# A macaron block with linear attention: new feature arithmetic, new shares of the engines, new order of loads

### Which function is being tuned?

```python
fm = elu + 1
def attn(x):
    q, k, v = fm(x @ wq + bq), fm(x @ wk + bk), x @ wv + bv      # split into heads
    kv = einsum('bnhd,bnhe->bhde', k, v)
    z = 1 / (einsum('bnhd,bhd->bnh', q, k.sum(axis=1)) + 1e-06)
    return einsum('bnhd,bhde,bnh->bnhe', q, kv, z).reshape(B, N, D) @ wo + bo
def ffn(x):
    x_prev = concatenate([zeros, x[:, :-1, :]], axis=1)
    xr, xk = mu_r * x + (1 - mu_r) * x_prev, mu_k * x + (1 - mu_k) * x_prev
    return sigmoid(xr @ W_r.T) * (square(relu(xk @ W_k.T)) @ W_v.T)
x = x + 0.5 * ffn(layernorm(x))
x = x + attn(layernorm(x))
x = x + 0.5 * ffn(layernorm(x))
```

### What was edited?

The key features become max(min(exp(s), 1), s + 1): the bias row is made with 1 added to it, ScalarE takes exp(s + 1 - 1) from the bank, and VectorE reads the bank itself. The query features become max(exp(-relu(-s)), s + 1) in the same way. Before, the banks of k and q were free after ScalarE's reads; now they are free after VectorE's. Key sums and denominators are copied by ScalarE instead of VectorE. VectorE makes var + eps and the shift, which GpSimd made, and the tiles of the normalization are shared out anew. x's first entry is loaded in two halves on two queues, the ffn weights are loaded apart from the attention weights, and the attention weights and the bias rows follow the first five entries of x. Unit 0 is transposed a second time into a bank of its own, so that VectorE and ScalarE read different banks. The last unit is finished and stored in three parts instead of two. The lists of all engines are reordered; of these only the start is shown.

```diff
-    POOLED = (1, 10)
+    SHARES = ((0, 3), (0, 2), (2, 0), (1, 1), (2, 1))
+
+    LAST_PARTS = (slice(0, 2), slice(2, 3), slice(3, 4))
...
-    def first_act_tile(u):
-
-        return 3 if u >= 22 else 1 if u >= 14 else 2
+    def shares(u):
+
+        return SHARES[0 if u == 0 else 1 if u == 1 else 2 if u < 12 else 3 if u < 22 else 4]
+
+    def pool_tiles(u):
+        return range(0, shares(u)[0])
+
+    def dve_tiles(u):
+        return range(shares(u)[0], sum(shares(u)[:2]))
+
+    def act_tiles(u):
+        return range(sum(shares(u)[:2]), T)
...
-            for c in range(B):
+            sp.dma_start(X[:, 0, 0:T // 2, :], tiles(x[0])[:, 0:T // 2, :]).then_inc(x_loaded[0], 16)
+            sp.dma_start(X[:, 1], tiles(x[1])).then_inc(x_loaded[1], 16)
+            sp.dma_start(X[:, 2], tiles(x[2])).then_inc(x_loaded[2], 16)
+            sp.dma_start(X[:, 3], tiles(x[3])).then_inc(x_loaded[3], 16)
+            sp.dma_start(X[:, 4], tiles(x[4])).then_inc(x_loaded[4], 16)
+            sp.dma_start(W[:, WQ:, :], w[:, WQ:, :]).then_inc(att_w_loaded, 16)
+            sp.dma_start(ROW[:], rows.partition_broadcast(P)).then_inc(rows_loaded, 16)
+            for c in range(5, B):
                 sp.dma_start(X[:, c], tiles(x[c])).then_inc(x_loaded[c], 16)
...
             def rstd_of(u):
 
                 r = u % 4
-                pool.wait_ge(mean_var_ready, u + 1)
+                pool.wait_ge(var_eps_done, u + 1)
                 if u >= 4:
-                    pool.wait_ge(xn_ready, u - 3)
-                    pool.wait_ge(xn_act_ready, u - 3)
-                nc.gpsimd.tensor_scalar(var_eps[r][:], mean_var[r][:, :, 1], 1.0, LN_EPS, ALU.mult,
-                                        ALU.add).then_inc(var_eps_done, 1)
-                nc.gpsimd.tensor_scalar(neg_mean[r][:], mean_var[r][:, :, 0], -1.0, 0.0, ALU.mult, ALU.add)
-                pool.wait_ge(var_eps_done, u + 1)
+                    pool.wait_ge(shift_ready, u - 3)
+                    if dved(u - 4):
+                        pool.wait_ge(xn_ready, dved(u - 4))
+                    if acted(u - 4):
+                        pool.wait_ge(xn_act_ready, acted(u - 4))
+                    if pooled(u - 4):
+                        pool.wait_ge(xn_pool_ready, pooled(u - 4))
                 nc.gpsimd.tensor_tensor(rstd[r][:], var_eps[r][:], minus_half[:], ALU.pow).then_inc(rstd_ready, 1)
+
+            @of(unit)
+            def normalize(u):
+                r, c, mine = u % 4, u % B, pool_tiles(u)
+                if not mine:
+                    return
                 pool.wait_ge(rstd_ready, u + 1)
-                nc.gpsimd.tensor_tensor(shift[r][:], neg_mean[r][:], rstd[r][:], ALU.mult).then_inc(shift_ready, 1)
-
-            @of(lambda u: pooled(u) > pooled(u - 1))
-            def normalize(u):
-                r, c = u % 4, u % B
-                pool.wait_ge(shift_ready, u + 1)
                 if u >= 4:
                     pool.wait_ge(t_ready, u - 3)
+                    if u == 4:
+                        pool.wait_ge(t0_copied, 1)
                     if att(u - 4):
                         pool.wait_ge(gram_ps_ready, atts(u - 4))
-                nc.gpsimd.tensor_scalar(xn[r][:, 0, :], X[:, c, 0, :], rstd[r][:, 0:1], shift[r][:, 0:1],
-                                        ALU.mult, ALU.add).then_inc(xn_pool_ready, 1)
+                for t in mine:
+                    last = nc.gpsimd.tensor_scalar(xn[r][:, t, :], X[:, c, t, :], mean_var[r][:, t, 0:1],
+                                                   rstd[r][:, t:t + 1], ALU.subtract, ALU.mult)
+                last.then_inc(xn_pool_ready, 1)
...
+                nc.gpsimd.tensor_scalar(R[:], ROW[:, BK, :], 1.0, 1.0, ALU.mult, ALU.add).then_inc(bias_step, 1)
...
+            act.dma_start(X[:, 0, T // 2:T, :], tiles(x[0])[:, T // 2:T, :]).then_inc(x_half_loaded, 16)
+            act.dma_start(W[:, W_R:WQ, :], w[:, W_R:WQ, :]).then_inc(ffn_w_loaded, 16)
             act.dma_start(COL[:], columns).then_inc(columns_loaded, 16)
-            act.dma_start(W[:], weights.rearrange("(i p) d -> p i d", p=P)).then_inc(weights_loaded, 16)
-            act.dma_start(ROW[:], rows.partition_broadcast(P)).then_inc(rows_loaded, 16)
...
                     act.wait_ge(kf_ready, n - 2)
-                flat = [r[u % 2][:].rearrange("p t d -> p (t d)") for r in (ek, rk)]
-                nc.scalar.activation(flat[0], bank_k[:], ACT.Exp)
-                nc.scalar.activation(flat[1], bank_k[:], ACT.Relu).then_inc(ek_ready, 1)
+                if n == 1:
+                    act.wait_ge(feature_consts, 4)
+                nc.scalar.activation(ek[u % 2][:].rearrange("p t d -> p (t d)"), bank_k[:], ACT.Exp,
+                                     bias=minus_1[:, 0:1]).then_inc(ek_ready, 1)
 
             @of(att)
             def features_q(u):
...
                 act.wait_ge(aq_ready, n)
                 if n > 2:
                     act.wait_ge(qf_ready, n - 2)
-                nc.scalar.activation(eq[u % 2][:], bank_q[:], ACT.Exp, bias=COL[:, BQ:BQ + 1])
-                nc.scalar.activation(rq[u % 2][:], bank_q[:], ACT.Relu, bias=COL[:, BQ:BQ + 1]).then_inc(eq_ready, 1)
+                if n == 1:
+                    act.wait_ge(feature_consts, 4)
+                nc.scalar.activation(neg_q[u % 2][:], bank_q[:], ACT.Relu, bias=neg_bq[:, 0:1],
+                                     scale=-1.0).then_inc(neg_q_done, 1)
+
+            @of(att)
+            def exp_q(u):
+
+                n = atts(u)
+                act.wait_ge(neg_q_done, n)
+                if n > 2:
+                    act.wait_ge(qf_ready, n - 2)
+                nc.scalar.activation(eq[u % 2][:], neg_q[u % 2][:], ACT.Exp, scale=-1.0).then_inc(eq_ready, 1)
 
             @of(att)
             def widen_z(u):
...
                                      ACT.Copy).then_inc(z_wide_ready, 1)
 
             @of(att)
+            def spread_ksum(u):
+
+                n = atts(u)
+                act.wait_ge(ksum_ps_ready, n)
+                if n == 1:
+                    act.wait_ge(masks_made, 4)
+                if n > 2:
+                    act.wait_ge(kvo_ready, n - 2)
+                    act.wait_ge(den_ps_ready, n - 2)
+                nc.scalar.activation(ksum[u % 2][:], bank_d[:, 0:1], ACT.Copy).then_inc(ksum_copied, 1)
+                act.wait_ge(ksum_copied, n)
+                nc.scalar.activation(ksum_head[u % 2][:], head_of[:], ACT.Copy,
+                                     scale=ksum[u % 2][:, 0:1]).then_inc(ksum_ready, 1)
+
+            @of(att)
+            def take_den(u):
+
+                n = atts(u)
+                act.wait_ge(den_ps_ready, n)
+                if n == 1:
+                    act.wait_ge(feature_consts, 4)
+                if n > 2:
+                    act.wait_ge(den_back, n - 2)
+                nc.scalar.activation(den[u % 2][:], bank_d[:, P:2 * P], ACT.Identity,
+                                     bias=den_eps[:, 0:1]).then_inc(den_done, 1)
...
             @of(unit)
+            def add_eps(u):
+
+                r = u % 4
+                dve.wait_ge(mean_var_ready, u + 1)
+                if u >= 4:
+                    dve.wait_ge(rstd_ready, u - 3)
+                nc.vector.tensor_scalar(var_eps[r][:], mean_var[r][:, :, 1], LN_EPS, None,
+                                        ALU.add).then_inc(var_eps_done, 1)
+
+            @of(unit)
+            def shift_of(u):
+
+                r = u % 4
+                dve.wait_ge(rstd_ready, u + 1)
+                if u >= 4:
+                    dve.wait_ge(xn_act_ready, acted(u - 4))
+                nc.vector.scalar_tensor_tensor(out=shift[r][:], in0=mean_var[r][:, :, 0], scalar=-1.0, in1=rstd[r][:],
+                                               op0=ALU.mult, op1=ALU.mult).then_inc(shift_ready, 1)
...
             def mix(u):
 
                 n = layers(u)
-                dve.wait_ge(mu_x_ready, n)
-                prev = bank_T[u % 2][:, 0:S - 1]
+                if u == 0:
+                    dve.wait_ge(t0_copied, 1)
+                    dve.wait_ge(xk_scaled, 1)
+                else:
+                    dve.wait_ge(mu_x_ready, n)
+                prev = (bank_T0_copy if u == 0 else bank_T[u % 2])[:, 0:S - 1]
                 for mixed, m, ready in ((xkT, MU_K, xk_ready), (xrT, MU_R, xr_ready)):
+                    if u == 0 and m == MU_R:
+                        dve.wait_ge(mu_x_ready, 1)
                     rest = mixed[u % 2][:, 1:S]
...
                     dve.wait_ge(kf2_done, n - 2)
-                nc.vector.scalar_tensor_tensor(out=kf[u % 2][:], in0=ek[u % 2][:], scalar=1.0, in1=rk[u % 2][:],
-                                               op0=ALU.min, op1=ALU.add).then_inc(kf_ready, 1)
+                nc.vector.scalar_tensor_tensor(out=kf[u % 2][:].rearrange("p t d -> p (t d)"),
+                                               in0=ek[u % 2][:].rearrange("p t d -> p (t d)"), scalar=1.0,
```

(276 more changed lines are left out.)

560 lines of the change are left out of this document (290 added, 270 removed).

### What did one profiled run look like?

One profiled execution on the slowest core, in us unless ns is written; L12 is line 12 of the kernel. 1 busy time (PEld: TensorE's weight loads), 2 busy tenths in 40 slices (PEclk: granted clock), 3 DMA queues, 4 the chain that ended last, 5 costly groups with the idle time before them and its releaser, 6 DMA issues.

```text
span 118.5 us, 2817 instructions
## 1 busy us (share of the span) xinstructions
PE 107.8 (91%) x829; PEld 90.0 (76%) x829; DVE 100.8 (85%) x366; ACT 94.6 (80%) x191; POOL 86.3 (73%) x161
## 2 busy tenths in 40 slices
PE   6929697997999999999999999999999999999960
PEld 6929366884956988779887798698687888888860
DVE  0568999899699599998789999999998999995761
ACT  1227689999977979899799638999979999999740
POOL 6147888988998979978993885399991716955660
PEclk9995999999999999999999999999999999999999
DMA  2999000000000000000000000000000000063456
GB/s 61 305 281 250 11 8 0 0 3 0 3 0 6 0 3 0 0 0 6 0 0 0 6 0 3 0 3 6 0 0 0 0 8 3 0 177 94 117 149 177
DMA packets 9679, 4.97 MB, mean 42 GB/s; under 512 B 448, under 2 KB 9664, under 8 KB 9664
## 3 DMA queue, kind: packets, MB, share of 16 engines
q1 hardware_dynamic: 8464, 4.20, 12.5%
q10 hardware_dynamic: 1200, 0.59, 1.8%
HBM read 2.69 MB, written 2.10 MB: 40 GB/s over the span
## 4 chain that ended last, share of the span: by engine, by line
PE 51%; POOL 21%; DVE 8%; issue 7%; DMA 7%; ACT 3%; SPq 1%; POOLq 0%; ACTq 0%
POOL rstd L238 7%; DMA X<-x 7%; PE bank L1073 6%; PE bank L1058 6%; PE bank L1098 5%; PE bank L1042 5%; PE bank L1143 5%; PE bank L1219 5%; PE bank L1118 5%; PE bank L1131 4%; DVE stats L669 3%; PE bank L1196 2%; POOL X L262 2%; POOL X L282 2%; POOL neg_mean L236 2%
## 5 line engine op out<-in xcount | busy, mean ns | idle before, releaser
L400 ACT ACTIVATE xn<-X,shift,rstd 128x128 f32<-128x128 f32 x54 | 24.0, 492 | 4.6 <-POOL shift L240 4.5
L238 POOL TENSOR_TENSOR rstd<-var_eps,minus_half 128x4 f32<-128x4 f32 x24 | 24.5, 1022 | 0.0
L669 DVE BATCH_NORM_STATS2 stats<-X 128x6 f32<-128x128 f32 x96 | 20.5, 276 | 2.9 <-POOL X L282 2.4
L282 POOL TENSOR_TENSOR X<-X,gated 128x512 f32<-128x512 f32 x15 | 19.0, 1277 | 3.9 <-DVE gated L715 3.9
L1058 PE MATMUL bank<-xkT,W 128*128 128x512 f32 x32 | 16.7, 603 | 1.4 <-DVE xkT L704 1.4
L1098 PEld LDWEIGHTS bank<-Wv,kact 128*128 128x128 f32 x128 | 15.6, 192 | 3.0 <-issue 2.4
L1042 PE MATMUL bank<-ident,xn 128*128 128x128 f32 x96 | 14.5, 276 | 3.7 <-ACT xn L400 2.2
L1042 PEld LDWEIGHTS bank<-ident,xn 128*128 128x128 f32 x96 | 11.5, 144 | 7.5 <-issue 7.4
L1073 PEld LDWEIGHTS bank<-W,xrT 128*128 128x128 f32 x128 | 15.6, 192 | 1.9 <-issue 1.3
L1073 PE MATMUL bank<-W,xrT 128*128 128x128 f32 x128 | 16.8, 276 | 0.0
L1098 PE MATMUL bank<-Wv,kact 128*128 128x128 f32 x128 | 16.3, 275 | 0.0
(11 more groups left out here) (77 smaller groups left out, 235.3 us busy)
## 6 DMA issues: line engine op xcount, KB each, us to landing
X<-x SPq DMA_DIRECT2D x8, 256.0 KB, 7.5
out<-X SPq DMA_DIRECT2D x7, 256.0 KB, 2.3
W<-weights ACTq DMA_DIRECT2D x1, 448.0 KB, 5.7
out<-X SPq DMA_DIRECT2D x2, 128.0 KB, 2.2
ROW<-rows ACTq DMA_DIRECT2D x1, 128.0 KB, 6.7
COL<-columns ACTq DMA_DIRECT2D x1, 2.0 KB, 2.8
```

What stands on the lines that cost most here:

```text
L238: nc.gpsimd.tensor_tensor(rstd[r][:], var_eps[r][:], minus_half[:], ALU.pow).then_inc(rstd_ready, 1)
L282: nc.gpsimd.tensor_tensor(X[:, u % B], X[:, u % B], gated[u % 2][:], ALU.add).then_inc(x_gated, 1)
L400: done = nc.scalar.activation(xn[r][:, t, :], X[:, c, t, :], ACT.Identity, bias=shift[r][:, t:t + 1], scale=rstd[r][:, t:t + 1])
L669: last = nc.vector.bn_stats(stats[r][:, t, :], X[:, c, t, :])
```

### How fast was the old version?

| what | before |
| --- | --- |
| time, median of 3 | 120.61 us |
| the profiled execution: its time, its span | 120.28 us, 118.5 us |
| busy PE / VectorE / ScalarE / GpSimd | 107.8 / 100.8 / 94.6 / 86.3 us |
| data read and moved between 3 and 12 us | 250 to 305 GB/s |
| GpSimd per unit: rstd; var_eps, neg_mean, shift | 1.022; 0.245, 0.246, 0.226 us |
| one tile's normalization: GpSimd, VectorE, ScalarE | 0.470, 0.350, 0.492 us |
| VectorE per attention unit: kf, qfT, ksum, ksum_head, den | 0.714, 0.693, 0.152, 0.238, 0.280 us |
| ScalarE per attention unit: ek, rk, eq, rq | 0.597, 0.594, 0.688, 0.690 us |
| VectorE per unit: statistics of four tiles, their gathering | 0.86, 0.38 us |
| TensorE, one projection of 512 tokens (two matmuls) in an unbroken row | 0.86 us |

### What was expected?

TensorE was taken to bound the kernel from about 42 us on, so the gain had to come before: 120.6 - 1.5 (earlier start) - 1.2 (GpSimd's chain) gave about 117.9 us, range 115.9 to 120.3.

### Did it help?

Slower: a run takes 2.6% more time than it did.

The changed kernel takes 123.27 us (123.04 to 123.52, 4 runs) against 120.31 us for the kernel before: a ratio of 1.026, with a 95% interval of 1.021 to 1.031. It is slower by more than 2%, where a gain of 2.7 us was forecast. The ratios leave out the executions of the kernel before that took over 1.5% longer than its fastest: one of these four (121.95 us), and four of the thirteen that were timed beside most of the experiments, whose other nine have a median of 120.60 us. The profiled execution took 123.46 us with a span of 121.7 us.

What follows compares the result with a forecast made beforehand.

Steps and rivals of the forecast that it cites:

- the price of the second tile: Normalization on GpSimd, before 42 us: a second tile of 0.470 us replaces three small steps per unit; 1.2 us credited.
- the earlier start: Start of the kernel: x loaded earlier and the mix put before unit 4's statistics let real matmuls start 1.5 us earlier.
- the limit: From about 42 us on: TensorE bounds the kernel, only less matmul work would help, and the change removes none.
- the attention stage as neutral: Attention stage: work moved to or from ScalarE, VectorE and GpSimd is worth at most about 0.5 us.
- The way to slower that the prediction named: Attention units: k and q banks, released by VectorE's maximum, delay TensorE 0.5 us in each of eight; ends at 121.9 us.
- the chance of 0.08 for slower: Whole kernel: slower by over 2% given 0.08, against 0.42 for within 2% and 0.50 for faster by over 2%.
- The sum: Whole kernel: 120.6 - 1.5 - 1.2, about 117.9 us.
- the two terms: Before 42 us: 1.5 us for the earlier start and 1.2 us for moving small steps from GpSimd to VectorE.
- the ramp and the tail: Between 13.7 and 42 us, 1.2 us credited for GpSimd's lighter chain; the tail of 4.9 us was to stay.

Runs made afterwards that it cites:

- the two kernels with forms by turns: The kernel before, with GpSimd's nine normalization tiles in five forms by turns, then in five further forms; only tile durations were read, no kernel time is given.

### Why was the prediction wrong?

**The main cause.** The change turned the normalization on GpSimd from x * rstd + shift into (x - mean) * rstd. On GpSimd a tensor_scalar with a subtract takes 0.80 us for a 128x128 float32 tile, with multiply and add 0.46 us. The changed kernel has 34 such tiles instead of 9, and 20 of them belong to units 2 to 11, which fill the pipeline in the first 42 us. With only the subtract replaced by the addition of a negated mean, and everything else of the change kept, the kernel took 117.28 us instead of 123.27. That is 6.0 us for the operation. It turns a change that gains 2.4% into one that loses 2.6%.

**The step that failed: the price of the second tile.** The prediction said that GpSimd gives up three small steps per unit (0.245 + 0.246 + 0.226 = 0.72 us) and takes a second tile of 0.470 us, which makes it 0.25 us lighter per unit, and credited 1.2 us for it. The 0.470 us was the duration of a multiply-add; the diff shows another pair of operations. At the measured 0.796 us, two tiles cost 1.59 us where one cost 0.46 before. GpSimd's load per unit then grows by about 1.13 - 0.72 = 0.4 us instead of falling by 0.25. At 0.45 us, two tiles are 0.90 us, and the balance is -0.28 us. GpSimd was already the main engine of the chain in the ramp, so its longer tiles reach the end: with nothing but the subtract and the wait that guards its operand put into the nine tiles of the kernel before, 3.0 us more on GpSimd made the kernel 3.1 us slower (123.71 against 120.60 us). In the changed kernel the chain puts 8.1% of 121.7 us, 9.9 us, on these tiles; with the add it is 4% of 115.5 us, some 4.5 us.

**Right: the earlier start.** 1.5 us was estimated for it. The first real matmul moved from 13.74 to 11.77 us, so 1.97 us. The gain was there and was spent afterwards: from that matmul to the end the span is 109.9 us instead of 104.8. In the four stretches from 8 to 48 us TensorE worked 32.51 us instead of 36.53, so about 4.0 us of matmul work was pushed behind the 48th microsecond. The view of the two kernels by stretches, the kernel before (its 17.03 us from 24 to 42 us stand among the rows of before):

```profile
8.00:16.00 8.00, 6.48 (x46) 5.62 (x47) 7.48 (x38) 5.07 (x11) 5.92 (x15) 0.79 0.50 132
16.00:24.00 8.00, 7.27 (x49) 5.75 (x50) 7.50 (x34) 8.00 (x18) 7.11 (x19) 1.00 0.01 2
...
42.00:48.00 6.00, 5.75 (x40) 4.65 (x39) 6.00 (x26) 5.13 (x13) 5.13 (x8) 1.00 0.00 1
```

and the changed kernel:

```profile
8.00:16.00 8.00, 5.76 (x44) 4.71 (x44) 8.00 (x42) 6.50 (x14) 5.54 (x7) 1.00 0.48 122
16.00:24.00 8.00, 6.77 (x41) 4.72 (x40) 5.66 (x25) 7.24 (x16) 7.29 (x14) 1.00 0.00 0
24.00:42.00 18.00, 15.97 (x105) 13.50 (x104) 12.70 (x51) 15.10 (x30) 17.69 (x20) 0.91 0.01 2
42.00:48.00 6.00, 4.01 (x28) 3.05 (x27) 5.51 (x23) 4.26 (x10) 5.45 (x8) 1.00 0.00 1
48.00:60.00 12.00, 12.00 (x103) 10.12 (x103) 9.90 (x35) 9.68 (x23) 11.15 (x13) 1.00 0.00 1
60.00:88.00 28.00, 28.00 (x239) 23.60 (x239) 26.12 (x93) 23.83 (x56) 21.49 (x26) 1.00 0.01 2
```

The columns are the stretch, its length, the busy time of PE, PEld, DVE, ACT and POOL, then the granted clock, the DMA share and GB/s. What the ramp loses can't be won back, since TensorE has no idle time left between 48 and 88 us.

**Right: the limit, and the attention stage as neutral.** The changed kernel keeps TensorE busy for 12.00 of 12.00 and 28.00 of 28.00 us between 48 and 88 us. The new features, the key sums and the denominators on ScalarE, and the later release of the banks of k and q cost nothing measurable there. TensorE waited for VectorE's key features once, for 1.3 us, before 48 us; with the add in place of the subtract that wait is gone. The way to slower that the prediction named, 0.5 us of waiting for these banks per attention unit and an end at 121.9 us, did not happen. The slower time came about by another way, and no rival priced GpSimd's new operation, so the chance of 0.08 for slower left it out.

**The sum, with the price mended.** The forecast was 117.9 us. With the addition in place of the subtract the kernel took 117.28 us. That it comes so close is in part luck, for the two terms were off in opposite directions. In its profile the first real matmul starts at 11.41 us, 2.3 us earlier than before, where 1.5 us was estimated; from there to the end the span is 104.1 us instead of 104.8, so only 0.7 us is left for the ramp and the tail, where 1.2 us was credited. The ramp as such did not get fuller: between 13.7 and 42 us TensorE was busy for 26.30 us, before for 26.41. VectorE, which took over the small steps and here the negated mean too, rose from 25.10 to 26.82 of these 28.30 us, and over the whole span GpSimd waited 16.8 us for its var + eps. What each other part of the change is worth was not measured apart.

**A wait can eat the same gain.** With x * rstd + shift on GpSimd and all else of the change, the time was 119.23 us: the tile is as fast (450 ns), but GpSimd sat idle for 8.0 us in nine waits for the shift, which VectorE now makes. In this run VectorE also waits until GpSimd has read the old shift. Against the 117.28 us of the form that needs rstd alone, this handover costs 1.95 us.

**The clock was not the cause.** Between 28 and 32 us the changed kernel had a granted clock of 0.62 (0.50 from 30 to 32 us, the lower level, 1.2 GHz), after TensorE had waited 2.03 us in one piece for the mix; eight matmuls took 1.92 us there instead of 1.06. Two of its four executions show a mean clock of 1.00 and took 123.04 and 123.08 us; the two others show 0.984 and 0.985 and took 123.46 and 123.52 us. So the fall goes with about 0.4 us, and without it the changed kernel is still 3 us slower than before. The kernel before with only the nine tiles changed has no fall that the kernel before lacks (0.79 from 8 to 16 us in both, 1.00 from 16 to 112 us) and still lost 3.1 us.

### What carries over to other kernels?

A row gives the price of an instruction in its exact form: engine, operation pair, operands, shape. When a diff moves work to an engine and rewrites the arithmetic by the way, compare the operations letter by letter before the old duration is taken, and give the engine of the chain a rival in which its instruction is twice as dear. On GpSimd, write x - m as x + (-m) when the negated value can be made where there is time, and keep the tile free of waits for a value that another busy engine makes late.

### What did the runs show of the hardware?

GpSimd's tensor_scalar on a 128x128 float32 tile depends on the operation: 336 ns for add and multiply with constants, 446 to 461 ns for multiply and add in either order with operands in memory, 612 ns for one subtract, 652 ns for subtract and multiply with constants, 730 ns for subtract and add with one operand, and 796 to 857 ns for a subtract and a multiply with two. These are medians; in the two kernels with forms by turns each rests on one or two tiles. A stride in the operand did not matter (452 ns with it). VectorE's tile with the same subtract and multiply has a median of 341 ns in the changed kernel and 340 ns before, so there the form is not slow; VectorE's multiply and add was not measured.

The Trainium skill, page "GPSIMD Engine Reference", section 4.1 "Engine selection", says of elementwise add, multiply and max on GpSimd that "1-input is roughly line-rate". This case comes near it for multiply and add (0.45 us, where VectorE's subtract and multiply took 0.34); the row does not speak of subtract, and a reader who takes it for every operation would be off by more than a factor of two (0.80 us).
